# Two attentions over 2,048 tokens on eight cores: moving projections and similarity between two program parts, and another layout for the register values

### What does this kernel compute?

```python
x = L0_attn_x                                    # (4, 2048, 256)
xn = layernorm(x)                                # no scale, no shift
# causal attention, 16 heads of 16 channels, values are xn itself
q, k = split(xn @ W_attn.T)
att = softmax(tril(q k^T * hd**-0.5))
y_a = (beta * att + alpha * Id - gamma * MeanOfEarlier) @ v
# second attention with two classes of tokens
q, k, v = split(xn @ W_qkv)                      # 5 register tokens ahead of each row
sim = mean over heads of cos(q_g, q)             # for all tokens of all rows of the batch
sim = (sim - sim.min()) / (sim.max() - sim.min())
pos = sim > 0.9
x_pos, x_neg = masked_attn(pos), masked_attn(~pos)   # keys: registers and one class
reg_out = (x_pos[:, :REG] + x_neg[:, :REG]) * 0.5
tok_out = where(pos, x_pos[:, REG:], x_neg[:, REG:])
out = concat(reg_out, tok_out) @ W_proj + b_proj
x = x + y_a + out
```

### Which lines change?

- First part: the similarity of four token blocks instead of eight, and in their place the first six projections (keys and queries of the first eight heads of the causal attention) with their split on ScalarE and VectorE, their stores, and the load of the first group of four heads. The core's own tokens come in four DMAs of four tiles each, ordered between the token blocks; normalization, base and transposes follow piece by piece. The fills of mask rows move from SyncE's queue in the second part to GpSimd's in the first.
- Second part: similarity blocks 4 to 7 are added, blocks 8 to 15 stay; the logarithm and exponential of the inverse root are done twice on ScalarE, the terms twice on VectorE. The six projections are gone from it.
- Register values: the probabilities become the stationary operand. 16 matmuls of [128 x 32] by [128 x 68] (four heads at once) replace 64 of [128 x 17] by [128 x 8]; the transpose after them becomes four small matmuls, one for each head.

```diff
-EARLY_FOURS = XBLOCKS // 8
+EARLY_FOURS = 1
...
-    jobs = [("w_mean",)] + [("q", blk, m) for blk in range(6) for m in range(KC)]
-    late = [("q", blk, m) for blk in (6, 7) for m in range(KC)]
-    jobs += turns[0:2] + [("w_norm", 0), ("w_norm", 1)] + turns[2:8] + late + means
+    jobs = [("w_mean",)] + [("q", blk, m) for blk in range(4 * EARLY_FOURS) for m in range(KC)]
+    jobs += turns((0, 1)) + [("w_norm", 0), ("w_norm", 1)] + turns((2, 3)) + SPLITS[:FIRST] + means
...
             sp.dma_start(const["w_f"][:, :, 0:C], ins["w_qkv"][:, :, 0:C]).then_inc(w_in, 16)
             tokens(0)
+            own(0)
+            tokens(1)
+            own(1)
+            sp.dma_start(bias[:, :], ins["b_proj"].partition_broadcast(P)).then_inc(bias_in, 16)
+            own(2)
+            tokens(2)
+            own(3)
+            sp.dma_start(const["w_a"][:, :, :], ins["w_attn"]).then_inc(weights_in[0], 16)
+            tokens(3)
...
+            for blk in range(4, 8):
                 tokens(blk)
-            sp.wait_ge(rest_in, 48)
+            for s in range(FIRST):
+                store_parts(sp, early, s, parts)
+            wait_stored(sp, spl, FIRST)
+            load(sp, ops, 0, parts, masks)
+            sp.wait_ge(nonreg_in, 16)
...
+            pe.wait_ge(scaled, 1)
+            for s, job in enumerate(SPLITS[:FIRST]):
+                out = begin(job)
...
+                project_tokens(nc, const, xn_t, similar, job, out).then_inc(made, 1)
...
+            pe.wait_ge(centred, 2)
+            similarity_dots(nc, dots, similar, 0).then_inc(dots_done, 1)
+            for pp in range(OWN // 2):
                 out = begin(("mean", pp))
                 pe.wait_ge(running_made, 2 * pp + 2)
...
+            for s in range(2, FIRST):
+                low(s)
+                scan(2 * s - 4)
+                scan(2 * s - 3)
...
-JOBS = (splits_of(CAUSAL)[:FIRST] + similarity_jobs(2) + VALUE_JOBS[:1] + similarity_jobs(3) + VALUE_JOBS[1:2]
-        + splits_of(CAUSAL)[FIRST:] + [("mean",)] + VALUE_JOBS[2:3] + splits_of(CLASS)[:4] + VALUE_JOBS[3:4]
+JOBS = (similarity_jobs(1) + VALUE_JOBS[:1] + similarity_jobs(2) + VALUE_JOBS[1:2] + similarity_jobs(3) + VALUE_JOBS[2:3]
+        + splits_of(CAUSAL)[FIRST:] + [("mean",)] + VALUE_JOBS[3:4] + splits_of(CLASS)[:4]
...
                     if i == REG_UNIT:
+
                         for jj in range(TILES):
-                            for h in range(HG):
-                                c = (jj * HG + h) * 8
-                                mm = nc.tensor.matmul(o_ps[32 * h:32 * h + VW, 0:8], v[:, jj, h0 + h, :],
-                                                      prob[:, s % PRING, 0, c:c + 8],
-                                                      start=(jj == 0), stop=(jj == TILES - 1))
+                            at = 32 * (jj % 4)
+                            mm = nc.tensor.matmul(o_ps[at:at + 32, 0:HG * VW],
+                                                  prob[:, s % PRING, 0, jj * HG * 8:(jj + 1) * HG * 8],
+                                                  v[:, jj, h0:h0 + HG, :].rearrange("p h e -> p (h e)"),
+                                                  start=(jj < 4), stop=(jj >= TILES - 4))
...
                     if units[u][1] == REG_UNIT:
-                        mm = nc.tensor.transpose(slots[0:8, k % SLOTS, 0:P], o_sb[:, u % 2, 0:8], ident)
+                        for h in range(HG):
+                            cols = slice(VW * h, VW * (h + 1))
+                            mm = nc.tensor.matmul(slots[0:8, k % SLOTS, cols],
+                                                  shape_const(const, "groups")[:, 8 * h:8 * h + 8],
+                                                  o_sb[:, u % 2, cols], start=True, stop=True)
```

More of the change, by code:

```diff
@@ L190, in similarity_norms, with first_inverse_root @@
     return mm
-def first_inverse_root(nc, act, sem, root, norms):
+def first_inverse_root(nc, act, sem, root, norms, before):
     nc.scalar.activation(root, norms, ACT.Ln).then_inc(sem, 1)
-    act.wait_ge(sem, 1)
+    act.wait_ge(sem, before + 1)
     nc.scalar.activation(root, root, ACT.Exp, scale=-0.5).then_inc(sem, 1)
@@ L246, in prepare @@
         xb, xb_in, w_c, w_dot = (similar[name] for name in ("xb", "xb_in", "w_c", "w_dot"))
-        square = [slot for which in ("kt", "qt") for ap in ops[which] for slot in slots_in(ap)]
+        square = slots_in(ops["kt"][BUFS - 1]) + slots_in(ops["qt"][BUFS - 1]) + [similar["term"]]
+        early = early_splitting(spl, ops)
         w_g = sb("w_g", [P, KC, C])
@@ L270, in prepare @@
         one_bit = sb("one_bit", [P, 2], I32)
-        bank = [ctx.enter_context(nc.psum_tensor(f"cls_bank{r}", [P, QB], F32)) for r in range(BANKS)]
-        dots, norms = slots[:, 0, :], slots[:, 1, :]
-        ahead_sums, begin_sums = slots[:, 2, 0:C], slots[:, 2, C:C + KC * OWN]
+        bank = [score[:, r, :] for r in range(BANKS)]
+        dots, norms = o_ps[:, :], score[:, SRING - 1, :]
+        ahead_sums, begin_sums = slots[:, 0, 0:C], slots[:, 0, C:C + KC * OWN]
         w_in = sem("w_in")
@@ L346, in begin, with turn @@
                 return bank[n % BANKS]
-            def norms_of(G):
-                pe.wait_ge(squared, 8 * (G + 1))
-                similarity_norms(nc, norms, const, square[4 * G:4 * G + 4], G).then_inc(norms_done, 1)
+            def turn(tb):
+                pe.wait_ge(xn_made, tb + 1)
+                for k in range(KC):
+                    out = begin(("turn", k, tb))
+                    for t in range(4):
+                        mm = nc.tensor.transpose(out[:, t * P:(t + 1) * P], xn[:, 4 * tb + t, k * P:(k + 1) * P],
+                                                 ident)
+                    mm.then_inc(made, 1)
             out = begin(("w_mean",))
@@ L359, in _ @@
             mm.then_inc(made, 1)
[L360 to L365, removed]
+            pe.wait_ge(centred, 1)
+            for blk in range(4 * EARLY_FOURS):
+                pe.wait_ge(xb_in[blk], 16)
+                for m in range(KC):
+                    out = begin(("q", blk, m))
+                    for k in range(KC):
+                        mm = nc.tensor.matmul(out, w_c[:, k, m * P:(m + 1) * P], xb[blk][:, k, :],
+                                              start=(k == 0), stop=(k == KC - 1))
+                    mm.then_inc(made, 1)
@@ L366, in project @@
+            pe.wait_ge(shapes_in, 16)
+            turn(0)
+            turn(1)
+            pe.wait_ge(ones_set, 1)
+            for half in range(2):
+                out = begin(("w_norm", half))
+                pe.wait_ge(rough_made, half + 1)
                 for k in range(KC):
-                    mm = nc.tensor.matmul(out[:, :], w_c[:, k, m * P:(m + 1) * P], xb[blk][:, k, :],
-                                          start=(k == 0), stop=(k == KC - 1))
+                    mm = nc.tensor.matmul(out, rough_ones[:, :], rough[:, half, k, :], start=(k == 0),
+                                          stop=(k == KC - 1))
@@ L369, in project @@
                 mm.then_inc(made, 1)
[L371 to L379, removed]
+            turn(2)
+            turn(3)
+            for t in range(TILES):
+                at = (OWN + 32) * (t % 2) + OWN - t // 2
+                mm = nc.tensor.matmul(ahead_sums[32 * (t % 4):32 * (t % 4) + 32, :],
+                                      shape_const(const, "tiles_ahead")[:, at:at + 32], xn[:, t, :],
+                                      start=(t < 4), stop=(t >= TILES - 4))
@@ new lines, in _ @@
+            mm.then_inc(ahead_made, 1)
+            pe.wait_ge(squared, 8)
+            similarity_norms(nc, norms, const, square, 0).then_inc(norms_done, 1)
+            pe.wait_ge(scaled, 1)
+            for s, job in enumerate(SPLITS[:FIRST]):
+                out = begin(job)
+                if job[3] == 0:
+                    pe.wait_ge(free[number["turn", KC - 1, KBLOCKS - 1] % BANKS], number["turn", KC - 1, KBLOCKS - 1] // BANKS + 1)
+                project_tokens(nc, const, xn_t, similar, job, out).then_inc(made, 1)
+                if s == 0:
+                    pe.wait_ge(ahead_copied, 1)
+                    for k in range(KC):
+                        mm = nc.tensor.matmul(begin_sums[:, k * OWN:(k + 1) * OWN], parts_ahead[:, k * P:(k + 1) * P],
+                                              shape_const(const, "groups")[:, 0:OWN], start=True, stop=True)
+                    mm.then_inc(begin_made, 1)
@@ L449, in _ @@
+            for blk in range(3):
                 for m in range(KC):
                     square_of(blk, m)
[L451 to L461, removed]
[L462 to L466 removed]
+            square_weights(0)
+            act.wait_ge(root_asked, 1)
@@ new lines, in _ @@
+            nc.scalar.activation(rstd[:, :], var[:, :], ACT.Sqrt).then_inc(rooted, 1)
+            for m in range(KC):
+                square_of(3, m)
+            square_weights(1)
+            copy_turned(0)
+            copy_turned(1)
```

(50 more changed lines are left out.)

350 lines of the change are left out of this document (149 added, 201 removed).

### What does the profiler show before the change?

How to read it: one execution, slowest core, us unless ns; L and a number is a source line. 1 busy time by engine, 2 the same in 40 slices (tenths; PEclk the granted TensorE clock), 3 DMA queues, 4 the chain that set the end, 5 groups by cost and what they waited for, 6 DMA issues and landing times. The chain is left out here.

```text
span 701.6 us, 13648 instructions; the slowest of 8 cores (694.9 to 701.6 us)
## 1 busy us (share of the span) xinstructions
PE 667.3 (95%) x5235; PEld 215.3 (31%) x5236; DVE 554.8 (79%) x1289; ACT 513.0 (73%) x630; POOL 90.4 (13%) x115
## 2 busy tenths in 40 slices
PE   7887999999989999999999999999999999999896
PEld 3353432334422323323323222222322222222223
DVE  3873358876778998999999999899999999998022
ACT  2246312434779898898888889999899888999783
POOL 4321000336212030030000300300012000000000
PEclk9998999999989999999999999999999999999999
DMA  8844740334600300302103000030000000000001
GB/s 238 226 143 146 166 80 1 83 68 98 131 3 2 69 2 23 55 1 47 32 1 75 2 2 3 16 60 2 2 1 1 1 1 2 2 1 1 2 23 38
DMA packets 17336, 32.46 MB, mean 46 GB/s; under 512 B 4664, under 2 KB 12352, under 8 KB 16376
## 3 DMA queue, kind: packets, MB, share of 16 engines
q1 hardware_dynamic: 17112, 31.20, 18.7%
q0 software_dynamic: 160, 0.39, 0.3%
HBM read 22.90 MB, written 7.37 MB: 43 GB/s over the span
## 5 line engine op out<-in xcount | busy, mean ns | idle before, releaser
L1661 ACT ACTIVATE prob<-att_score 128x1024 f32<-128x1024 f32 (+1 forms) x452 | 398.2, 931 | 58.5 <-PE att_score L1520 43.5
L1764 DVE TENSOR_REDUCE att_part_max<-slots 128x1 f32<-128x512 f32 x522 | 329.5, 683 | 18.8 <-PE slots L1449 14.2
L1449 PE MATMUL slots<-ops_kt,ops_qt 58*128 58x512 f16 (+1 forms) x738 | 193.8, 375 | 6.5 <-DVE att_part_max L1764 4.0
L1520 PE MATMUL att_score<-ops_qt,ops_kt 60*128 60x512 f16 (+3 forms) x896 | 167.8, 362 | 6.9 <-ACT prob L1661 2.9
L1553 PE MATMUL att_o_ps<-prob,v_f 128*17 128x512 f32 x1024 | 134.4, 598 | 0.0
L1449 PEld LDWEIGHTS slots<-ops_kt,ops_qt 58*128 58x128 f16 x738 | 52.4, 93 | 151.8 <-DVE att_part_max L1764 101.6
L1761 DVE CUSTOM_DVE_ANT_0 att_unread<-slots,late 128x256 f32<-128x256 f32 (+1 forms) x122 | 63.1, 546 | 26.6 <-PE slots L1449 25.5
L1520 PEld LDWEIGHTS att_score<-ops_qt,ops_kt 60*128 60x128 f16 x896 | 43.1, 94 | 132.5 <-ACT prob L1661 99.4
L1553 PE MATMUL att_o_ps<-prob,v_a 128*17 128x512 f32 (+3 forms) x768 | 81.0, 494 | 0.0
L1755 DVE CUSTOM_DVE_ANT_0 sim_tokens<-slots,sim_tokens 128x512 f32<-128x512 f32 x94 | 61.6, 686 | 9.2 <-ACT sim_tokens L1646 6.8
L1646 ACT ACTIVATE sim_tokens<-att_score 128x1024 f32<-128x1024 f32 x47 | 48.1, 1022 | 4.1 <-PE att_score L1461 4.1
(11 more groups left out here) (196 smaller groups left out, 490.1 us busy)
## 6 DMA issues: line engine op xcount, KB each, us to landing
sim_tokens<-in_x_t SPq DMA_DIRECT2D x16, 512.0 KB, 14.0
k_parts<-prob SPq DMA_DIRECT2D x32, 128.0 KB, 2.4
ops_kt<-k_parts SPq DMA_DIRECT2D x16, 256.0 KB
prob<-in_x_own SPq DMA_DIRECT2D x1, 2048.0 KB, 14.7
q_parts<-prob SPq DMA_DIRECT2D x16, 128.0 KB, 2.4
ops_kt<-k_parts SPq DMA_DIRECT2D x16, 128.0 KB
ops_qt<-q_parts SPq DMA_DIRECT2D x16, 128.0 KB
ops_qt<-q_parts SPq DMA_DIRECT2D x16, 64.0 KB
```

The source lines that it names most:

```text
L1449: nc.tensor.matmul(slots[:, k % SLOTS, 0:w], qt[n % BUFS][rows, a, q0:q0 + P], kt[n % BUFS][rows, a, kb * QB:kb * QB + w], start=True, sto ...
L1520: mm = nc.tensor.matmul(pair[:, par, lo:QB], kt[n % BUFS][rows, a, j * P:(j + 1) * P], qt[n % BUFS][rows, a, i * QB + lo:(i + 1) * QB], st ...
L1661: nc.scalar.activation(prob[:, s % PRING, heads, lo:QB], score[:, banks, lo:QB], ACT.Exp, scale=SCALE).then_inc(exp_done, 1)
L1764: nc.vector.tensor_reduce(most, read, AX.X, ALU.max).then_inc(slot_used, 1)
```

### How fast was the old version?

| | us |
|---|---|
| median of 3 runs | 704.39 (704.12 to 707.74) |
| profiled execution, its own time | 703.46 |
| profiled execution, span of the slowest core (core 6) | 701.6 (cores: 694.9 to 701.6) |
| PE busy | 667.3 (95%) |
| DVE busy | 554.8 (79%) |
| ACT busy | 513.0 (73%) |
| POOL busy | 90.4 (13%) |

### What was expected?

TensorE, busy 95% of the span, was taken to bound the kernel. The terms gave 704.4 + 1.5 (boundary) - 1 (maxima) - 2 (register values) = 702.9 us; the stated forecast was 702.5 us, range 695 to 709.

### Faster or slower?

The kernel now needs 0.99% more time.

| | before | after |
|---|---|---|
| time, us | 704.25 | 712.75 |
| ratio to before | 1 | 1.0099 (95%: 1.0064 to 1.0135) |
| profiled execution, span of the slowest core | 701.6 | 711.0 |
| PE busy | 667.3 | 667.8 |
| DVE busy | 554.8 | 556.0 |

The change made the kernel about 1% slower. TensorE is busy as long as before, so what came in is idle time of TensorE. Executions in which the cores of one die ran at a lower clock are left out of every ratio, which is therefore not the quotient of the medians above, and the last two kernels of the table of experiments have none, since on their chip that befell the kernel before each time.

The account below looks back on a forecast made before the run.

Parts of the forecast that it names:

- TensorE's work is only moved: Whole kernel: similarity and projections only change places, so TensorE's work counts once either way; first part has 7.4 us less.
- The break-even point of the boundary: End of first part: the change breaks even if the second part starts at 57.1 instead of 64.47 us.
- the forecast that it would end at about 58.5 us: End of first part: VectorE's longer chain behind the weight scales starts the second part there, a loss of about 1.5 us.
- The gap at the boundary: TensorE's idle time ahead of the second part: 4.68 us, expected to stay.
- The rival: Late boundary, theory B of the experiments: TensorE itself is late, by its token wait and the clock after; no chance given.
- The earlier maxima: VectorE's stream of maxima: earlier load starts it some 30 us sooner, worth 1 us or less.
- The register values: Register unit: 1.22 us of instructions become about 0.5, the turn grows about 0.2, in four units: some 2 us gained.
- The strongest way to slower: Boundary and jobs: VectorE's chain and twice-done inverse root hold TensorE 6 us longer, about 709 us; slower overall: 0.22.

Follow-up runs that it names:

- the last two kernels of the table of experiments: Load of the first group issued at the second part's start, in the changed kernel and in the refilled, early-root, no-GpSimd-copies kernel; no ratio, boundaries 66.1 and 58.1 us.

### Why was the prediction wrong?

The prediction was 702.5 us (its terms add up to 702.9) with a range of 695 to 709 us; the changed kernel takes 712.75 us (ratio 1.0099). Below, the boundary is the first matmul of the second part, ahead of which every engine has ended the first part. Point by point:

**TensorE's work is only moved: right.** Its busy time is 667.3 us before and 667.8 us after. From the first matmul of the second part to the end the median core takes 5.0 us more; 7.4 us of work came in and the register layout gives 2.1 us back.

**The break-even point of the boundary: right as a frame, wrong in its use.** The first part lost 7.4 us of TensorE work, so its end had to come 7.4 us sooner, at 57.1 us on the core that was slowest before. The step that failed is the next one, the forecast that it would end at about 58.5 us. It ended at 68.6 us on the slowest core, and on the median core at 66.0 us after 61.0 us: 11.5 us of loss by the slowest cores where 1.5 us stood in the sum. With 11.5 us in that place the sum gives 712.9 us.

**The main cause: VectorE has nearly twice the work behind the weight scales.** On the slowest cores the scales are made at 44 us in both kernels. Behind them VectorE had 12.1 us of work before (scans, base, means). The change puts the six splits there (4.1 us), the normalization of q_g with its products (2.6 us) and the dot weights (2.3 us), 21.1 us in all. It waits 2.2 us in short gaps for ScalarE and for its own semaphores, and two small copies and the spaces between instructions take the rest: 24.1 us, to 68.3 us, 0.3 us before the second part starts. TensorE was done with its projections and dots at 58.5 us and had then only short transposes, for which it waited. The prediction named splits, scans, base and means as one chain behind the scales, but gave the chain no sum: by the rows of the kernel before, these alone end at 44 + 12.1 + 4.1 = 60.2 us, already later than 58.5 us. It left out that the change also puts the normalization of q_g and the dot weights behind the scales, 4.9 us more, which makes 65 us without any wait.

**The gap at the boundary was no fixed cost.** The prediction kept TensorE's idle time of 4.68 us ahead of the second part as it was. In the kernel before, this was a wait for ScalarE, whose inverse root and last cast ended 0.3 us ahead of the second part on all eight cores. The change took both away from there; TensorE's gap is 1.50 us now, and behind VectorE instead. TensorE was not the last to end the first part in either kernel.

That VectorE's chain sets the end, and not something else that ends beside it, is shown by the traces and by edits. On all eight cores of the changed kernel VectorE's last instruction ends 0.3 us ahead of the second part, SyncE's 1.5 us and ScalarE's 9.2 us. From the scales to the second part the median core takes 24.4 us, and 18.7 us before. With the load of the first group moved behind the boundary it was still 24.4 us, and VectorE still ended last. With the low halves of the splits taken off VectorE it was 23.0 us. With the same VectorE instructions reordered, so that 4.9 us of them came ahead of the scales and the rest filled its waits, it was 23.2 us and the boundary came at 63.6 us instead of 66.0 us, with SyncE's load now last; with the load moved out of this kernel's way too, the square root taken earlier and GpSimd's copies on ScalarE, it was 20.2 us. With the early root and the copies moved but the load in place the boundary came at 60.9 us, and the ratio fell from 1.0099 to 1.0054 (executions of 706.5 to 709.4 us against 712.0 to 713.4 us); most of that gain is that the scales were made sooner, at 37.1 us instead of 41.3 us.

The rival, that TensorE itself is late by its wait of 5.8 us for tokens and the low clock after it, fails as the reason for the later boundary: what is ahead of the scales did not grow, for the median core has them at 41.3 us and had them at 42.3 us before. In the kernel with its boundary at 60.9 us TensorE still waits 3.2 us for the third token block on the slowest core, and its sixteen instructions behind it take 10.0 us. Loading three token blocks ahead of the own tokens again brought 1.6 us, all ahead of the scales, with TensorE ready no sooner by the median core, and so is no evidence for either. How much sooner the scales could be with neither the wait nor the low clock was not measured.

**Why each repair alone paid little.** Two other limits stood right behind. One is GpSimd: with the square root taken earlier, VectorE began to normalize 4.3 us sooner, and the boundary moved by 1.2 us. The normalization took 7.5 us instead of 5.3 us beside two casts of GpSimd, and an instruction on 4 elements in each partition took 3.70 us and ended with GpSimd's copies; with these gone it took 0.17 us. With the six low halves given to GpSimd, VectorE's sixteen scans took 11.03 us where 6.12 us is their time without it. The Trainium skill, "SBUF — State Buffer", section "SBUF: two separate sides", says that VectorE and GpSimd share one pair of ports as an exclusive lock, for an instruction of VectorE in a two-port mode, or with two inputs from SBUF beside one of GpSimd that reads SBUF, and that whichever starts first has it for its whole instruction; by that rule the scans and the small scaling would wait and a reduction from PSUM would not. The traces agree in which instructions were slowed: the scans and the small scaling were, and the reduction of the scales from PSUM was not, two instructions that took 1.33 us beside the copies and 1.29 us in the kernel that has none on GpSimd. They agree in the length of the wait for the scans, of which none took over 1.42 us beside subtractions of 1.15 to 1.41 us. They do not for the small scaling: its 3.70 us are the length of some ten copies, where the rule gives one. That the ports are the cause of either was not shown by a run. The other limit is SyncE: behind the last split come the stores, the wait for them and the issue of the load, 6.7 us; on the slowest core of the changed kernel this ended at 67.1 us, 1.2 us ahead of VectorE. Shortening VectorE's tail therefore paid only until SyncE's stood last, at 66.1 us on the slowest core of the reordered kernel; moving the load out then brought another 2.8 us.

**The earlier maxima are worth little: right.** The prediction gave them 1 us at most. The stream of maxima started before 95 us instead of behind it, and its plain maxima then stood at zero from 155 to 195 us until the jobs had ended. A lead in front of a gate that opens by other work is spent in waiting there. Their worth alone was not measured; the moved work and the register layout leave only 0.3 us of the rest unexplained, less than the scatter.

**The register values: right.** 2 us were forecast; with this part alone the kernel before had the ratio 0.9971 (0.9946 to 0.9995), 2.0 us faster. One unit's product fell from 1.22 to 0.68 us.

**The strongest way to slower, as the prediction named it** (VectorE's chain and the twice-done inverse root hold TensorE 6 us longer), had its first half right and the size too small: 10.0 us more than forecast at the boundary of the slowest cores. The second root left no sign: the rest of the kernel is as long as the moved work explains.

What stays open: how far the boundary could come down with SyncE's stores and load also out of the way and the events planned for it. In the one kernel that tried to move the load with the other repairs, it came to 58.1 us, still 4.5 us above the median core's break-even of 53.6 us (61.0 less 7.4), and the second part lost 6 us, on the slowest core 4.5 us of it by a wait for the load.

### What carries over to other kernels?

When work moves across a point where all engines meet, count the work of each engine behind the last thing that all of them wait for, not that of the engine that bounds the kernel as a whole: here TensorE lost 7.4 us of work in the stretch and yet the second part began 5.0 us later, because VectorE got 9 us more behind that point. Before an idle gap at such a point is carried over into a sum, find which engine it waits for: here it was ScalarE before and VectorE after. Measure a repair together with the limits next in line (here an engine whose work slows VectorE's instructions, and a queue that issues a load), for alone it can look worthless. And read which gate a stream stands at before a lead is given a price.

### What did the runs show of the hardware beyond what was expected?

- A VectorE instruction on 128x4 fp32 values took 3.70 us beside GpSimd's run of 16 copies, one every 0.35 us: it ended with the whole run and not with one copy. In the changed kernel the same stretch of VectorE also ran beside the copies. On cores 3 and 4, where the copies had begun 1.8 us before it, the instruction took 3.7 to 3.8 us, as it did where it took 3.70 us (1.9 us). On the other six cores the copies had begun 2.1 to 2.2 us before it; there it took 0.17 or 0.44 us, and eight of the small instructions behind it 0.29 to 0.44 us each instead of 0.16 to 0.17 us. What decides between the two was not tried.
- After TensorE's gap of 5.78 us the granted clock was 0.50 (1.2 GHz) for some 4 us of matmuls, and the sixteen instructions behind the gap cost 2.6 us more than at the full clock. The same happened behind the boundary (0.50 from 68.6 to 71 us), where eight instructions took 5.06 us instead of 3.70 us.
